# Start addresses of the SBUF buffers: weights at 64 modulo 128 bytes, other large buffers at 0 modulo 128

## The diff under test

Every buffer of 512 bytes or more for each partition gets a start at a chosen remainder modulo 128: 64 for the weight buffers (wqkv_hi, wqkv_lo, w_hi0, w_lo0, w_hi1, w_lo1, and shared_raw, which lies where w_lo0 comes later), 0 for all others. Smaller buffers are still rounded up to 64 bytes. No instruction, wait or order is changed, only addresses. Added up from the sizes in the code, the starts before were (modulo 128, from the first buffer's start): slot 0 of the weights, a_hi, a_lo, s_h_hi, wqkv_hi and wqkv_lo at 0; slot 1 of the weights, w_raw_next, s_h_lo, k_stack, q_stack, probs, pt and pt_prev at 64.

```diff
-    def sb(self, name, shape, dtype=F32):
+    def end(self):
+        return self.start + self.taken
+
+    def pad(self, n, name):
+        if n:
+            self.stack.enter_context(self.nc.sbuf_tensor(name + "_pad", [P, n // 4], F32))
+            self.taken += n
+
+    def sb(self, name, shape, dtype=F32, at=0):
         size = mybir.dt.size(dtype)
         for n in shape[1:]:
             size *= n
-        self.taken += -(-size // LINE) * LINE
+        if size >= 8 * LINE:
+            self.pad((at - self.end()) % (2 * LINE), name + "_before")
+        self.taken += -(-size // 32) * 32
         tensor = self.stack.enter_context(self.nc.sbuf_tensor(name, shape, dtype))
-        if 0 < size % LINE <= LINE // 2:
-            self.stack.enter_context(self.nc.sbuf_tensor(name + "_pad", [P, LINE // 8], F32))
+        self.pad(-self.end() % LINE, name)
         return tensor
...
-        self.wqkv_hi = t.sb("wqkv_hi", [P, KD, 3 * D], F32R)
-        self.wqkv_lo = t.sb("wqkv_lo", [P, KD, 3 * D], F32R)
+        self.wqkv_hi = t.sb("wqkv_hi", [P, KD, 3 * D], F32R, LINE)
+        self.wqkv_lo = t.sb("wqkv_lo", [P, KD, 3 * D], F32R, LINE)
...
-        self.w_hi = [t.sb("w_hi0", [P, 3 * KD * F], F32R)]
+        self.w_hi = [t.sb("w_hi0", [P, 3 * KD * F], F32R, LINE)]
...
-        self.w_lo = [t.sb("w_lo0", [P, 3 * KD * F], F32R)]
+        self.w_lo = [t.sb("w_lo0", [P, 3 * KD * F], F32R, LINE)]
...
-        self.w_hi.append(t.sb("w_hi1", [P, 3 * KD * F], F32R))
+        self.w_hi.append(t.sb("w_hi1", [P, 3 * KD * F], F32R, LINE))
...
-        self.w_lo.append(t.sb("w_lo1", [P, 3 * KD * F], F32R))
+        self.w_lo.append(t.sb("w_lo1", [P, 3 * KD * F], F32R, LINE))
```

More of the change, by code:

```diff
@@ L86, with __init__ @@
 class Tensors:
-    def __init__(self, nc, stack, sems):
-        self.nc, self.stack, self.sems, self.taken = nc, stack, sems, 0
-    def sb(self, name, shape, dtype=F32):
+    def __init__(self, nc, stack, sems, start=0):
+        self.nc, self.stack, self.sems, self.start, self.taken = nc, stack, sems, start, 0
+    def end(self):
[5 more added lines that the diff above has]
+    def sb(self, name, shape, dtype=F32, at=0):
         size = mybir.dt.size(dtype)
@@ L1646, in for_shared @@
     def for_shared(self, t):
-        self.w_hi = [t.sb("w_hi0", [P, 3 * KD * F], F32R)]
+        self.w_hi = [t.sb("w_hi0", [P, 3 * KD * F], F32R, LINE)]
         with ExitStack() as shared_raw:
-            self.shared_raw = Tensors(t.nc, shared_raw, t.sems).sb("shared_raw", [P, 3 * KD * F])
-        self.w_lo = [t.sb("w_lo0", [P, 3 * KD * F], F32R)]
+            self.shared_raw = Tensors(t.nc, shared_raw, t.sems, t.end()).sb("shared_raw", [P, 3 * KD * F], F32, LINE)
+        self.w_lo = [t.sb("w_lo0", [P, 3 * KD * F], F32R, LINE)]
         self.s_h_hi = t.sb("s_h_hi", [P, 2, KD, TILE], F32R)
@@ L1655, in for_experts @@
         self.raw_next = t.sb("w_raw_next", [P, 3 * KD * F])
-        self.w_hi.append(t.sb("w_hi1", [P, 3 * KD * F], F32R))
+        self.w_hi.append(t.sb("w_hi1", [P, 3 * KD * F], F32R, LINE))
         with ExitStack() as until_split:
-            self.for_list(Tensors(t.nc, until_split, t.sems))
-        self.w_lo.append(t.sb("w_lo1", [P, 3 * KD * F], F32R))
+            self.for_list(Tensors(t.nc, until_split, t.sems, t.end()))
+        self.w_lo.append(t.sb("w_lo1", [P, 3 * KD * F], F32R, LINE))
     def for_list(self, t):
@@ L1690, in adaln_block @@
         with ExitStack() as attention_only:
-            third = Tensors(nc, attention_only, sems)
+            third = Tensors(nc, attention_only, sems, whole.end())
             g.for_attention(third)
@@ L1695, in adaln_block @@
             with ExitStack() as until_gated:
-                second = Tensors(nc, until_gated, sems)
+                second = Tensors(nc, until_gated, sems, third.end())
                 g.for_setup(second)
                 with ExitStack() as project_only:
-                    first = Tensors(nc, project_only, sems)
+                    first = Tensors(nc, project_only, sems, second.end())
                     g.for_project(first)
@@ L1706, in adaln_block @@
                 with ExitStack() as project_room:
-                    shared = Tensors(nc, project_room, sems)
+                    shared = Tensors(nc, project_room, sems, second.end())
                     g.for_shared(shared)
@@ L1710, in adaln_block @@
             with ExitStack() as gated_room:
-                tiles = Tensors(nc, gated_room, sems)
+                tiles = Tensors(nc, gated_room, sems, third.end())
                 g.for_tiles(tiles)
                 assert tiles.taken <= second.taken
-        later = Tensors(nc, stack, sems)
+        later = Tensors(nc, stack, sems, whole.end())
         g.for_experts(later)
```

## The computation

```python
h = _layernorm(x) * (1 + ca) + sa
x = x + ga * attention(h, Wq, Wk, Wv, Wo)     # 16 heads of 16, causal window of 128
h = _layernorm(x) * (1 + cb) + sb
x = x + gb * ffn(h)
# ffn: geglu(x, w1, w2, w3) = gelu(x @ w1) * (x @ w2) @ w3, 256 -> 1024 -> 256
shared = geglu(xf, w1s, w2s, w3s)
idx = argmax(xf @ Wg)                          # one of 8 experts for each token
final = sum over e of where(idx == e, geglu(xf, W1[e], W2[e], W3[e]), 0)
return shared + final
```

## Baseline

| | before |
|---|---|
| median of three runs | 1122.12 us |
| profiled execution, its own time | 1123.68 us |
| its span | 1122.1 us |
| PE busy | 1043.3 us (93%) |
| PEld busy | 968.5 us (86%) |
| DVE busy | 793.4 us (71%) |
| ACT busy | 618.7 us (55%) |
| POOL busy | 515.9 us (46%) |
| mean granted TensorE clock | 0.983 |

### Its profile

The page is one execution under the profiler, slowest core; times in us unless marked ns, Lnnn a source line. Parts: engine busy times, 40 slices in busy tenths (PEclk is TensorE's granted clock), DMA queues, the critical chain, the costliest instruction groups (busy, mean ns, idle before and its releaser), DMA issues.

```text
span 1122.1 us, 29889 instructions
## 1 busy us (share of the span) xinstructions
PE 1043.3 (93%) x10749; PEld 968.5 (86%) x10750; DVE 793.4 (71%) x1802; ACT 618.7 (55%) x1617; POOL 515.9 (46%) x982
## 2 busy tenths in 40 slices
PE   4989799999999997898999999999999999999995
PEld 4887577777777776888999999999999999999995
DVE  5997799999999998457654444447577766657553
ACT  3665688888888887422433333335365544535332
POOL 5664267777777776300010000023556566555442
PEclk9999899999999998899999999999999999999998
DMA  5998744554755440040140101014143244141110
GB/s 163 314 314 301 208 130 132 149 145 130 237 153 143 135 132 16 11 145 20 39 142 30 34 24 39 29 39 145 53 151 114 91 159 159 47 159 44 48 44 28
DMA packets 130016, 128.93 MB, mean 115 GB/s; under 512 B 9456, under 2 KB 119024, under 8 KB 129904
## 3 DMA queue, kind: packets, MB, share of 16 engines
q1 hardware_dynamic: 118240, 89.17, 26.2%
q0 software_dynamic: 11664, 38.28, 10.0%
HBM read 89.66 MB, written 37.75 MB: 114 GB/s over the span
## 4 chain that ended last, share of the span: by engine, by line
PE 53%; DVE 1%; issue 0%; POOL 0%; ACT 0%; POOLq 0%; DVEq 0%; ACTq 0%
PE s_ps L502 11%; PE s_ps L504 11%; PE s_ps L503 11%; PE pt_ps L1537 3%; PE pt_ps L1536 3%; PE pt_ps L1538 3%; PE pt_ps L1211 2%; PE pt_ps L1213 2%; PE pt_ps L1212 2%; PE o_ps L1514 1%; PE o_ps L1251 1%; POOL out_dram L1379 0%; DVE high_is L980 0%; DVE chunk_at L986 0%; DVE gated_y L901 0%
## 5 line engine op out<-in xcount | busy, mean ns | idle before, releaser
L502 PE MATMUL s_ps<-s_h_hi,w_lo 128*128 128x256 f32 x1152 | 325.8, 283 | 1.3 <-issue 1.1
L503 PE MATMUL s_ps<-s_h_lo,w_hi 128*128 128x256 f32 x1152 | 323.5, 281 | 0.0
L504 PE MATMUL s_ps<-s_h_hi,w_hi 128*128 128x256 f32 x1152 | 323.0, 280 | 0.0
L502 PEld LDWEIGHTS s_ps<-s_h_hi,w_lo 128*128 128x128 f32 x1152 | 217.2, 189 | 2.0 <-issue 1.9
L503 PEld LDWEIGHTS s_ps<-s_h_lo,w_hi 128*128 128x128 f32 x1152 | 217.8, 189 | 0.1
L504 PEld LDWEIGHTS s_ps<-s_h_hi,w_hi 128*128 128x128 f32 x1152 | 217.8, 189 | 0.0
L131 POOL TENSOR_TENSOR scrap<-scrap 128x1 f32<-128x1 f32 x130 | 38.9, 306 | 318.9 <-PE o_ps L1251 176.9
L675 POOL TENSOR_SCALAR_AFFINE_SELECT pt_prev<-pt 128x1024 f16<-128x1024 f16 x128 | 139.7, 1091 | 83.3 <-DVE pt L834 56.4
L1446 ACT ACTIVATE gelu<-s_ps 128x256 f32<-128x256 f32 x160 | 61.2, 382 | 177.6 <-PE s_ps L504 176.5
L786 ACT ACTIVATE gelu<-s_ps 128x256 f32<-128x256 f32 x128 | 49.2, 384 | 195.5 <-PE s_ps L504 195.5
L894 DVE TENSOR_TENSOR a<-gelu,s_ps 128x256 f32<-128x256 f32 x128 | 53.8, 421 | 141.9 <-ACT gelu L786 140.6
(11 more groups left out here) (243 smaller groups left out, 3215.9 us busy)
## 6 DMA issues: line engine op xcount, KB each, us to landing
w_raw_next<-in_W POOLq DMA_DIRECT2D x21, 1024.0 KB, 7.2
qk_scratch<-qk_hilo SPq DMA_DIRECT2D x16, 1024.0 KB, 4.3
q_stack<-qk_scratch SPq DMA_DIRECT2D x128, 128.0 KB, 3.0
k_stack<-qk_scratch SPq DMA_DIRECT2D x128, 128.0 KB, 3.1
v_scratch<-v_rows SPq DMA_DIRECT2D x16, 400.0 KB, 2.6
v_win<-v_scratch SPq DMA_DIRECT2D x32, 200.0 KB, 3.5
x_res<-in_x SPq DMA_DIRECT2D x16, 256.0 KB, 2.8
h_rows_scratch<-h SPq DMA_DIRECT2D x32, 128.0 KB, 3.0
```

The source lines that it names most:

```text
L502: nc.tensor.matmul(out, l_lo, r_hi, start=(i == 0), stop=False)
L503: nc.tensor.matmul(out, l_hi, r_lo, start=False, stop=False)
L504: last = nc.tensor.matmul(out, l_hi, r_hi, start=False, stop=(i == n - 1))
```

## Forecast, written ahead of the run

TensorE was taken to bound the kernel from about 520 us on. Moving slot 0 added +1 us and the attention buffers 0, so 1122.1 + 1 = 1123 us, no change, with a range of 1114 to 1129 us.

## Measured

New time over old: 0.9939, so faster.

The change makes the kernel a little faster: 1113.88 us (median of six runs, 1112.0 to 1119.14) against 1121.8 us before (median of six runs, 1119.12 to 1124.99), a ratio of 0.9939 with a 95% interval of 0.992 to 0.9957. 1123 us with a range of 1114 to 1129 us had been forecast. The profiled execution after took 1116.91 us with a span of 1115.3 us, at a mean granted clock of 0.983 as before; PE is busy 1036.4 us against 1043.3 us and its weight loads (PEld) 962.4 against 968.5 us; DVE, ACT and POOL are within 1.4 us of before.

The account below looks back on a forecast made before the run.

Parts of the forecast that it names:

- What bounds the kernel: From about 520 us on TensorE bounds the kernel, busy 198.21 of 200 us between 700 and 900 us.
- the move of the attention buffers: Attention buffers move together from 64 to 0; nothing in the rows priced that, so it was put at 0.
- two tiles of equal length were read as equal paces: Feed-forward tiles, 17.55 us in slot 1, 17.51 in slot 0: moving slot 0 costs +0.04 us a tile, +1 us in all.
- The claim that down takes the same time in both slots: In down, loads and streamed operands share the remainder in slot 0, differ in slot 1, yet the tile takes the same time.
- the kernel before did not hold the new arrangement: For the weights, the kernel before was said to hold both arrangements: slot 0 at 0, slot 1 at 64 modulo 128.
- The pace that was measured: A pass of gate and up follows the one before it every 6.00 us / 51 = 0.1176 us.
- The other side: Conflict in attention made worse or better: 2% of 430 us, 9 us, so 1131 or 1114 us; faster 0.21, slower 0.18.

## Afterwards

### Why the prediction was wrong

A tile is 256 tokens. Its gate and up are 96 passes of TensorE (a piece of weights is loaded, the tokens, as a high and a low part, stream past it), its down is 48 (activations are loaded, weights stream). The experts' weights lie in one of two places, slot 0 and slot 1, and each slot has 10 of the 20 routed tiles. The pace of a phase is the mean distance between the starts of its passes.

- **What bounds the kernel was right.** TensorE sets the time from about 520 us on, and only its pace could pay: between 700 and 900 us it was busy 198.21 us before and after, with 1675 and 1696 matmuls. Leaving the move of the attention buffers at 0 was right too: the first shared tile mark came at 489.19 us before and 490.33 us after.
- **The main cause of the gain.** In this kernel TensorE runs its passes slower when the buffers that it loads from and streams from at the same time all begin at the same place modulo 256 bytes, and faster when they begin an odd multiple of 64 apart. With all large buffers equal modulo 256 every phase ran at 119.7 to 120.0 ns and the kernel took 1128.19 us; after the change the phases run at about 117.8 or 113.4 ns and the kernel takes 1113.88 us. From the mean paces, gate and up of slot 1 gave 10 tiles x 96 passes x (118.55 - 114.81) ns = 3.6 us, down of slot 0 in the routed tiles 10 x 48 x (119.89 - 117.32) ns = 1.2 us, and the shared net 16 x (96 x 0.84 + 48 x 1.12) ns = 2.2 us; together with small terms 7.0 us. Measured were 6.8 us by the ratio 0.9939, and 7.9 us between the medians.
- **The step that failed: two tiles of equal length were read as equal paces.** The prediction said that a tile takes 17.55 us with weights at 64 and 17.51 us with weights at 0, so the place of the weights does nothing. The two lengths are equal because two opposite effects cancel. In the stretch of slot 1 down ran at 117.8 ns and gate and up at 119.3 ns, in that of slot 0 down at 119.9 ns and gate and up at 117.8 ns; over 48 and 96 passes that is 17.11 and 17.06 us. The claim that down takes the same time in both slots was drawn from the whole tile and was false: over all routed tiles before, down ran at 119.89 ns in slot 0 and 116.45 ns in slot 1, in three phases of slot 1 at 113.3 ns. That the one stretch of slot 1 came so close to slot 0 was luck as well: the other stretch of slot 1 between the second and the third tile of an expert takes 17.19 us in the same trace (start us, us).

```profile
947.06 0.58 ACT L1436 ACTIVATE s_h_hi<-o_ps 128x512 fp32r<-128x512 f32 x1
...
964.25 0.58 ACT L1436 ACTIVATE s_h_hi<-o_ps 128x512 fp32r<-128x512 f32 x1
```

- **The second failing step: the kernel before did not hold the new arrangement.** The prediction took slot 1 as a picture of what the change does everywhere. But the change also moves s_h_lo, the low part of the tokens, from 64 to 0, and in slot 1 that buffer shared the weights' remainder. With s_h_lo alone put back to 64 the kernel took 1120.44 us, so about 70% of the gain hangs on it; in slot 0 one pass in six then started 127 to 128 ns after the one before, always behind a pass that streams s_h_lo, and the others about 117 ns. With s_h_lo alone moved in the kernel before, a phase of gate and up in slot 1 ran at 113.3 ns (5 of 10 phases did), and in slot 0, where it now met weights at 0, at 120.0 ns; the time was 1124.09 us. The buffer's old place stood in the list of start addresses, and no term of the sum priced it.
- **The pace that was measured was the one that does not change.** The prediction read 117.6 ns a pass in gate and up of slot 0; after the change that phase runs at 117.8 ns. None of the other three (gate and up of slot 1, down of either slot) was read.
- **The other side had been placed in the wrong stage.** 9 us had been allowed for a conflict in attention, by 2% of 430 us; the size was near by luck, for the 7.9 us between the medians came from the feed-forward nets.
- **Where a page and the measurement differ.** The Trainium skill, "SBUF — State Buffer", section "Who interferes with whom", lists two independent read ports for TensorE, one for the streamed operand and one for weight loads, and says that TensorE never waits on anyone. By that rule no start address would matter, and the time would have stayed at 1121.8 us. The runs differ: exchanging nothing but addresses moved the time between 1112.87 and 1128.19 us, and the measurement decides. The Trainium skill, "TensorE: Matmul & The Clock Gate", section "Back-to-back issue gap", says that the spacing in a stream of loads and matmuls is set by both; its formula for an isolated matmul gives an estimate of 256 / 2.4 + 2.5 = 109 ns for 256 columns. No phase here was faster than 113.3 ns, and how far above that it lay depended on the operands' starts.

What stays open: how the two reads hold each other up is argued from the paces and was not observed itself. One equal pair does not always cost: before, the high part of the tokens began at the same place as slot 0's weights modulo 256, and gate and up of slot 0 still ran at 117.8 ns in 9 of 10 phases and at 119.9 ns in one. Which of the faster paces a phase takes is not decided by the remainders alone: with equal addresses, gate and up of slot 1 after the change ran at 113.4 to 113.7 ns in 7 phases and at 117.8 ns in 3. The kernel that moved only the weights of slot 0 and the low part of the tokens took 1118.05 us and gained 2.6 us where 7 had been expected, since it never found the faster pace in gate and up. By the starts added up from the sizes in the code, over all traces that pace came in gate and up only where both token buffers stood 192 bytes past the weights modulo 256, in 19 of 30 such phases, all of slot 1; where they stood odd multiples of 64 off but one or both of them 64 past, as in both slots of that kernel, 0 of 40 phases had it. No run moved a buffer from 64 to 192 past and nothing else, so this is a pattern and not a shown cause.

### What to carry to other kernels

Where TensorE is the bound and every pass brings a new load, look at the starts of the loaded and the streamed buffer: with every pair equal modulo 256 all phases here were slow (about 120 ns), and with every pair an odd multiple of 64 apart nearly all ran at 113.4 or 117.8 ns. Let every pair count, the low parts as well as the high ones; it costs only padding. And when two configurations of one kernel are compared as a natural experiment, compare them phase by phase and over more than one tile: equal totals can hide opposite effects.

### What the runs showed of the hardware that was not expected

- The pace of a phase is nearly quantised. At a granted clock of 1.00 phases mostly ran close to 113.4, 117.8 or 119.9 ns, and kept the pace from first to last pass. 120.0 and 113.3 ns are 288 and 272 cycles at 2.4 GHz, 16 cycles apart. 117.8 ns is not a mix of the two: after the change, in gate and up of slot 0, nearly all passes are 116 to 119 ns apart.
- 128 bytes apart is no full cure. With weights and all other buffers at 0 modulo 128, where the operands differed by 128 modulo 256 down ran at 118.64 ns in the mean, between the 119.85 ns of equal starts and the 116.92 ns of the kernel after; gate and up with one part of the tokens equal and the other 128 apart ran at 117.85 ns in slot 0 and 119.80 ns in slot 1. 256 apart counts as equal: with the two parts of the tokens at 0 and 256 past the weights modulo 512 (slot 0, s_h_lo alone moved) gate and up ran at 119.97 ns.
